# One 192-column product per tile spreads h, and the node-by-edge one-hot is compared from distances made by ScalarE

**Profiler page.** How to read it: one execution, slowest core, us unless ns; L and a number is a source line. 1 busy time by engine, 2 the same in 40 slices (tenths; PEclk the granted TensorE clock), 3 DMA queues, 4 the chain that set the end, 5 groups by cost and what they waited for, 6 DMA issues and landing times.

```text
span 2108.3 us, 45175 instructions
## 1 busy us (share of the span) xinstructions
PE 1263.7 (60%) x11423; PEld 1143.5 (54%) x11423; DVE 1280.1 (61%) x7378; ACT 1376.2 (65%) x3900; POOL 1576.4 (75%) x1670
## 2 busy tenths in 40 slices
PE   7676555656555664556655566565666556656555
PEld 6665545555544554555555555455555555545445
DVE  3786656566556665656665566565666555656555
ACT  3696666666666665666666666566666666666665
POOL 7777777777777777777777777777777777777774
PEclk8676665566566666655655655555565565556665
DMA  7333333333233332333333333333333333333331
GB/s 250 88 100 88 86 78 87 87 89 87 78 87 87 88 88 76 87 87 87 87 79 86 87 88 87 78 86 86 88 88 86 79 86 87 87 86 79 87 88 44
DMA packets 169471, 187.26 MB, mean 89 GB/s; under 512 B 126146, under 2 KB 126358, under 8 KB 169315
## 3 DMA queue, kind: packets, MB, share of 16 engines
q0 software_dynamic: 53152, 107.98, 20.0%
q1 hardware_dynamic: 114897, 76.96, 12.9%
q10 hardware_dynamic: 1266, 0.93, 0.1%
HBM read 175.64 MB, written 10.07 MB: 88 GB/s over the span
## 4 chain that ended last, share of the span: by engine, by line
POOL 70%; issue 24%; PE 3%; DVE 1%; POOLq 1%; DMA 1%; ACT 0%; ACTq 0%; DVEq 0%
POOL got L632 70%; PE ps_acc L991 1%; DMA batt_bc<-in_L_gnn_Watt_b 0%; POOLq L630 0%; PE ps_row L898 0%; PE ps_spare L898 0%; PE ps_spare L894 0%; PE ps_hd L945 0%; PE ps_hd L884 0%; PE ps_hot L930 0%; PE ps_row L894 0%; ACT weight L777 0%; POOLq L363 0%; DVE hx L1151 0%; PE ps_hd L874 0%
## 5 line engine op out<-in xcount | busy, mean ns | idle before, releaser
L632 POOL DMA_INDIRECT got<-table,src_i x1631 | 1546.0, 948 | 497.1 <-issue 496.8
L991 PE MATMUL ps_acc<-got,weight 128*128 128x65 f32 x3322 | 606.5, 339 | 7.5 <-ACT weight L777 7.1
L991 PEld LDWEIGHTS ps_acc<-got,weight 128*128 128x128 f32 x3322 | 564.4, 254 | 57.9 <-issue 31.9
L747 ACT ACTIVATE edge<-edge 128x256 f32<-128x256 f32 (+1 forms) x444 | 176.6, 399 | 628.0 <-DVE edge L1233 627.1
L1233 DVE TENSOR_TENSOR edge<-edge,got 128x256 f32<-128x256 f32 (+1 forms) x444 | 183.6, 414 | 599.7 <-DMA got<-table,src_i 522.3
L777 ACT ACTIVATE weight<-hot,arg 128x128 f32<-128x128 bf16 x1661 | 507.3, 386 | 41.7 <-DVE arg L1288 26.9
L957 PE MATMUL ps_row<-ident,part_max 128*1 128x128 f32 x222 | 64.5, 393 | 747.7 <-issue 743.7
L957 PEld LDWEIGHTS ps_row<-ident,part_max 128*1 128x1 f32 x222 | 12.6, 80 | 761.1 <-issue 761.1
L945 PEld LDWEIGHTS ps_hd<-h,hotT 128*128 128x128 bf16 x4983 | 292.4, 135 | 1.2 <-ACT hotT L730 1.2
L945 PE MATMUL ps_hd<-h,hotT 128*128 128x64 bf16 x4983 | 287.8, 242 | 0.9 <-DVE h L1213 0.9
L1244 DVE CUSTOM_DVE_ANT_0 edge<-edge,ps_hd 128x64 f32<-128x64 f32 x1661 | 266.3, 215 | 5.6 <-issue 5.1
(11 more groups left out here) (134 smaller groups left out, 1336.0 us busy)
## 6 DMA issues: line engine op xcount, KB each, us to landing
edge<-in_edge_attr SPq DMA_DIRECT2D x110, 480.0 KB
got<-table,src_i POOLq DMA_INDIRECT x1631, 2.5
table<-hx SPq DMA_DIRECT2D x12, 512.0 KB
hw<-table SPq DMA_DIRECT2D x111, 32.0 KB
xw<-in_x SPq DMA_DIRECT2D x111, 32.0 KB
out<-y_out SPq DMA_DIRECT2D x111, 32.0 KB
x_piece<-in_x SPq DMA_DIRECT2D x3, 768.0 KB, 6.0
row_i<-in_dst SPq DMA_DIRECT2D x110, 1.0 KB
```

What stands on the lines that cost most here:

```text
L632: pool.indirect_dma_start(got[b.four][:, g, 0:2 * D], None, table, bass.IndirectOffsetOnAxis(ap=src_i[b.four][:, g:g + 1], axis=0))\
L747: act.activation(edge[b.two][:, a:z, :], edge[b.two][:, a:z, :], ACT.Tanh).then_inc(tanh_done[c], 1)
L991: last = pe.matmul(a_sum, weight[:, g, :], got[b.four][:, g, D:2 * D + 1], start=(g == 0), stop=(g == tiles(b) - 1))
```

**Timings so far.**

| | before |
|---|---|
| time, median of 3 runs | 2110.61 us (2110.25 to 2110.66) |
| the profiled execution: time, span | 2110.11 us, 2108.3 us |
| GpSimd busy | 1576.4 us (75%) |
| ScalarE busy | 1376.2 us (65%) |
| VectorE busy | 1280.1 us (61%) |
| TensorE matmul busy | 1263.7 us (60%) |
| mean granted TensorE clock | 0.625 of full speed |
| chain of waits | GpSimd 70%, issue 24%, TensorE 3%, VectorE 1% |
| DMA moved | 187.26 MB, mean 89 GB/s |

**Computes.**

```python
h_trans = features @ Watt_w.T + Watt_b
h_src, h_dst = h_trans[src], h_trans[dst]
e_raw = jnp.sum(h_dst * jnp.tanh(h_src + e_r), axis=-1, keepdims=True)
e_ij = leaky_relu(e_raw * scaling)
max_score = segment_max(e_ij, dst)
exp_e = jnp.exp(e_ij - max_score[dst])
alpha = exp_e / (segment_sum(exp_e, dst)[dst] + 1e-09)
h_neigh = segment_sum(features[src] * alpha, dst)
h_out = leaky_relu((features + h_neigh) @ W1_w.T + W1_b + (features * h_neigh) @ W2_w.T + W2_b)
out = layernorm(features + h_out)
```

**Modification.**

`dst` of a window, with one id before it, is now loaded into all 128 partitions (`dst_all`) by one broadcast DMA in place of the short row load. ScalarE computes the absolute difference of each id and the partition's node number into `off` (bf16); VectorE compares it with zero, which gives `hotT` directly. The transposes of `hot` and their two PSUM copies are gone. One product with the three parts of h side by side (192 columns) writes three results to PSUM, two tiles a bank in four banks, and VectorE's dot runs over all three with a broadcast of the edge row, its elementwise output going to PSUM. The column `sel` is copied by VectorE from `hotT`. The products are issued by chunk rather than by piece (two chunks), and VectorE's order of adds and dots in the step is altered.

```diff
+        dst_all = [sb(f"dst_all{k}", [P, W + TILES + 1], I32) for k in range(2)]
+        off = [sb(f"off{p}", [P, 2 * CHUNK, P], BF16) for p in range(NP)]
+        node = [sb(f"node{k}", [P, 1]) for k in range(2)]
+        node_all = sb("node_all", [P, WINDOWS])
...
-        ps_hd = [bank(f"ps_hd{k}") for k in range(NP)]
-        ps_hot = [bank(f"ps_hot{k}", BF16) for k in range(NP)]
+        ps_hd = [bank(f"ps_hd{k}") for k in range(CHUNK)]
...
         def expanded(g):
 
-            k = g % (2 * CHUNK)
-            return ps_hd[g // (2 * CHUNK)][:, k * D:(k + 1) * D]
+            k = g % 2 * 3 * D
+            return ps_hd[g // 2 % CHUNK][:, k:k + 3 * D].rearrange("p (a d) -> p a d", d=D)
 
         def node_rows(t, b, a, z):
 
...
-            def load_row(b):
-
-                o = edge_at(b)
-                if b.known and b.n == 0:
-                    sp.dma_start(row_i[0][:, 2:ROW].rearrange("a (p e) -> a p e", e=2),
-                                 dst[TILES - 1:P * TILES - 1].rearrange("(a p g) -> a p g", a=1, g=TILES)[:, :, 0:2],
-                                 allow_slow_non_contiguous=True).then_inc(row_in[0], 16)
-                    sp.dma_start(row_i[0][:, 1:ROW + 1:ROW - 1],
-                                 dst[0:2 * (W - 1)].rearrange("(a e c) -> a e c", a=1, c=W - 1)[:, :, 0:1]
-                                 .rearrange("a e c -> a (e c)"),
-                                 allow_slow_non_contiguous=True).then_inc(row_in[0], 16)
-                    return
-                sp.dma_start(row_i[b.two][:, 0:ROW].rearrange("a (p e) -> a p e", e=2),
-                             dst[bass.ds(o - 1, tiles(b) * P)].rearrange("(a p g) -> a p g", a=1, g=tiles(b))[:, :, 0:2],
-                             allow_slow_non_contiguous=True).then_inc(row_in[b.two], 16)
-                sp.dma_start(row_i[b.two][:, ROW:ROW + 1], dst[bass.ds(o + tiles(b) * P - 1, 1)].rearrange("(a e) -> a e", a=1))\
-                    .then_inc(row_in[b.two], 16)
+            def load_dst_all(b):
+
+                first = 1 if b.known and b.n == 0 else 0
+                size = tiles(b) * P + 1 - first
+                sp.dma_start(dst_all[b.two][:, first:first + size],
+                             dst[bass.ds(edge_at(b) - 1 + first, size)].rearrange("(a w) -> a w", a=1)
+                             .to_broadcast([P, size])).then_inc(dst_all_in[b.two], 16)
 
...
+                    sp.wait_ge(off_set[NP - 1], ahead.n - 1)
+                    load_dst_all(ahead)
...
-            def copy_hot(b, p):
+            def offsets(b, p):
 
                 a, z = piece(b, p)
-                act.wait_ge(hot_ps[p], b.n + 1)
-                if follows(b, 2):
-
-                    act.wait_ge(hd_ready[p], b.n - 1)
-                ps = ps_hot[p][:, 0:(z - a) * P].rearrange("p (g e) -> p g e", e=P)
-                if p == NP - 1:
-                    if follows(b, BUFS):
-
-                        act.wait_ge(carry_ps, b.n - (BUFS - 1))
-                    act.activation(sel[b.four][:, :], ps[:, z - a - 1, P - 1:P], ACT.Copy, bias=1.0, scale=-1.0)
-                act.activation(hotT[b.two][:, a:z, :], ps, ACT.Copy, bias=1.0, scale=-1.0).then_inc(hot_sb[p], 1)
+                t = tiles(b)
+                if p == 0:
+                    act.wait_ge(dst_all_in[b.two], (b.twos + 1) * 16)
+                    act.wait_ge(node_set, b.n + 1)
+                if follows(b, 1):
+
+                    act.wait_ge(hotT_built[p], b.n)
+                ids = dst_all[b.two][:, 1:1 + t * P].rearrange("p (e g) -> p g e", g=t)
+                act.activation(off[p][:, 0:z - a, :], ids[:, a:z, :], ACT.Abs, bias=node[b.two][:, 0:1])\
+                    .then_inc(off_set[p], 1)
 
...
+                act.activation(row_here[k][:, :].rearrange("a (p e) -> a p e", e=2),
+                               dst_all[b.two][0:1, 0:(P + 1) * t].rearrange("a (p g) -> a p g", g=t)[:, :, 0:2],
+                               ACT.Copy, scale=FAR).then_inc(ids_set, 1)
 
...
-            def transpose_hot(b, p):
-                pe.wait_ge(hot_built[PIECE_CHUNKS[p][-1]], b.n + 1)
-                if follows(b, 1):
-                    pe.wait_ge(hot_sb[p], b.n)
-                for g in range(*piece(b, p)):
-                    k = g - piece(b, p)[0]
-                    last = pe.transpose(ps_hot[p][:, k * P:(k + 1) * P],
-                                        hot[b.four][:, g, :], ident16[:, :])
-                last.then_inc(hot_ps[p], 1)
-
-            def expand(b, p):
-
-                pe.wait_ge(hot_sb[p], b.n + 1)
-                if p == 0:
+            def expand(b, c):
+
+                pe.wait_ge(hotT_built[c // 2], b.n + 1)
+                if c == 0:
                     pe.wait_ge(h_mid, b.n + 1)
                     pe.wait_ge(h_low, b.n + 1)
-                if follows(b, 1):
-
-                    pe.wait_ge(scored[PIECE_CHUNKS[p][-1]], b.n)
-                for g in range(*piece(b, p)):
-                    for part in range(3):
-                        last = pe.matmul(expanded(g), hotT[b.two][:, g, :], h3[b.two][:, part, :],
-                                         start=(part == 0), stop=(part == 2))
-                last.then_inc(hd_ready[p], 1)
+                if c >= 2:
+                    pe.wait_ge(scored[c - 2], b.n + 1)
+                elif follows(b, 1):
+
+                    pe.wait_ge(scored[c + 2], b.n)
+                for g in range(*cols(b, c)):
+                    last = pe.matmul(expanded(g).rearrange("p a d -> p (a d)"), hotT[b.two][:, g, :],
+                                     h3[b.two][:, :, :].rearrange("p a d -> p (a d)"), start=True, stop=True)
+                last.then_inc(hd_ready[c], 1)
 
...
                 if exists(b):
                     expand(b, 0)
                     expand(b, 1)
-                if exists(nxt):
-                    transpose_hot(nxt, 0)
-                    transpose_hot(nxt, 1)
                 if exists(prev):
                     sum_edges(prev, 0)
                     sum_edges(prev, 1)
+                if exists(b):
+                    expand(b, 2)
                 if exists(before):
                     transpose_sum_prod(before)
                 if exists(prev) and carried(prev):
@@ -1031,6 +1021,7 @@
                 if exists(prev):
                     sum_edges(prev, 2)
                 if exists(b):
+                    expand(b, 3)
                     lay_rows(b)
                 if exists(prev):
                     sum_edges(prev, 3)
...
+                dve.tensor_scalar(node_all[:, :], base_all[:, 0:WINDOWS], number[:, 0:1], -1.0, ALU.add, ALU.mult)\
+                    .then_inc(node_all_set, 1)
...
+                dve.tensor_copy(node[b.two][:, :], column).then_inc(node_set, 1)
...
+            def mark_nodes(b, p):
+
+                a, z = piece(b, p)
+                if follows(b, 2):
+
+                    dve.wait_ge(consts, 5)
+                    dve.wait_ge(hd_ready[PIECE_CHUNKS[p][-1]], b.n - 1)
+                dve.wait_ge(off_set[p], b.n + 1)
+                dve.tensor_scalar(hotT[b.two][:, a:z, :], off[p][:, 0:z - a, :], 0.0, None, ALU.is_equal)\
+                    .then_inc(hotT_built[p], 1)
+
+            def take_last(b):
+
+                dve.wait_ge(hotT_built[NP - 1], b.n + 1)
+                if follows(b, BUFS):
+
+                    dve.wait_ge(carry_ps, b.n - (BUFS - 1))
+                dve.tensor_copy(sel[b.four][:, :], hotT[b.two][:, tiles(b) - 1, P - 1:P]).then_inc(sel_set, 1)
+
...
-                dve.wait_ge(hd_ready[c // 2], b.n + 1)
+                dve.wait_ge(hd_ready[c], b.n + 1)
                 for g in range(a, z):
                     last = dve.tensor_tensor_reduce(
-                        out=edge[b.two][:, g, :], in0=edge[b.two][:, g, :],
+                        out=expanded(g), in0=edge[b.two][:, g:g + 1, :].to_broadcast([P, 3, D]),
                         in1=expanded(g), scale=1.0, scalar=0.0,
...
                     split_h(nxt, 0)
                 if exists(b):
                     set_gaps(b)
+                    dot(b, 0)
                     add(b, 1)
-                    dot(b, 0)
+                if exists(nxt):
+                    mark_nodes(nxt, 0)
+                if exists(b):
+                    dot(b, 1)
                     add(b, 2)
-                    dot(b, 1)
                 if exists(nxt):
                     split_h(nxt, 1)
+                    mark_nodes(nxt, 1)
+                    take_last(nxt)
                 if exists(b):
                     add(b, 3)
                     dot(b, 2)
```

More of the change, by code:

```diff
@@ L159, in gnn_layer @@
         got = [sb(f"got{k}", [P, TILES, 2 * D + 1]) for k in range(BUFS)]
-        row_i = [sb(f"row_i{k}", [1, ROW + 1], I32) for k in range(2)]
         hw = [sb(f"hw{k}", [P, D]) for k in range(2)]
@@ L179, in gnn_layer @@
         from_last = [sb(f"from_last{k}", [P, TILES]) for k in range(2)]
-        row_here = [sb(f"row_here{k}", [1, ROW + 1]) for k in range(2)]
```

(50 more changed lines are left out.)

**Effect.** The edit cost 0.81% of the run time.

The changed kernel takes 2127.87 us (median of 7 runs, 2124.16 to 2133.11) against 2110.66 us before (8 runs, 2109.67 to 2112.45): 17 us more, a ratio of 1.0081 with a 95% interval of 1.0069 to 1.0093.

What follows compares the result with a forecast made beforehand. The prediction took GpSimd's gathers as the bound, about 2044 us plus head and tail within the 2110.6 us before; the change added about 1 us. It forecast 2112 us, with a range of 2107 to 2158 us.

Steps and rivals of the forecast that it cites:

- the likeliest case: Whole kernel: time within 0.2% of the kernel before, 2112 us, chance 0.54; faster had 0.08 and slower 0.38.
- rival: VectorE's long compares keep GpSimd from writing descriptors: 0.2 us for each of two in 109 windows, 44 us, 2155 us; slower 0.38.
- the sum: Whole kernel: 2110.6 us plus about 1 us, with GpSimd's instructions unchanged and head and tail changing by under 1 us.
- GpSimd sets the pace: GpSimd's 1631 gathers: 948 ns busy plus 305 ns between, 1.253 us a tile, about 2044 of 2110.6 us.
- The step that failed: VectorE's single-source SBUF operations: a 64-element scale takes 326 ns, hinting that it waits, but it did not stretch the gathers.
- VectorE's added work: VectorE, each window: dots 1.9 us, two compares at most 1.0 us each, copies 0.3; at most 4.2, fitting 5.0 of waits.
- ScalarE's distance passes: ScalarE: two distance passes replace two evictions of 950 ns with the same element count, taken as equal.
- The broadcast of dst: DMA, 0.98 MB a window: makes gathers land later, but four buffers absorb that.

**Why the prediction was right and wrong.**

The forecast was 2112 us as the likeliest case, with a range of 2107 to 2158 us, and 38% for slower. The time of 2127.9 us is inside the range, but the likeliest case, no change, did not come. The range reached that far only because its upper end was set by a rival, in which the new compares keep GpSimd from writing descriptors. That mechanism came, at a smaller size and with a second part, the adds, that the price left out. That the time fell inside so wide a range says little about the sum.

- GpSimd sets the pace with 1631 indirect gathers at 1.253 us each, and waits for no one. Right, also after: it waited 2.5 us in all for buffers. Therefore every nanosecond on a gather counts 1631 times, and 377.6 us more work on VectorE and 215.8 us more on ScalarE did not set the end by themselves.
- The step that failed is the judgement that VectorE's single-source SBUF instructions do not hold GpSimd up ("it did not stretch the gathers"). The prediction looked at a scale of 64 elements, a single-source SBUF instruction of VectorE, took its mean of 326 ns as a hint that it waits for something, and dismissed the other direction because the gathers' mean was not long. The scale was a poor guide: in the kernel before 26 gathers started under one, it ran on for at most 0.23 us past their start, and 25 of them were stretched by less than 0.03 us. The new compares are longer (416 ns for 314 in the median scale) and did stretch gathers. The harmlessness of VectorE's instructions held only for the moments at which VectorE's instructions fell in the kernel before. The adds began just behind a gather's start (277 of 444 in its first 0.25 us); gathers that did start under an add were stretched there as well, 72 of them by 5.2 us.
- **The main cause of the 17 us** is that GpSimd's gather, when it starts while VectorE runs certain instructions that work inside SBUF, is held until about the end of that instruction. The kinds that matter here are a single-source bf16 compare inside SBUF and an add of two SBUF tiles. The change adds 222 such compares, and fills VectorE so that its adds too fall across starts of gathers. In the trace after, 81 gathers lost 9.9 us to compares, and 100 lost 11.9 us to adds (5.2 us before). Two such compares a window, added alone to the kernel before, made it 0.70% slower (0.54 to 0.87%); the same compares against zeros in PSUM, 650 ns long in place of 411, changed it by 0.03% (-0.06 to 0.13%). In the changed kernel that PSUM form took the loss from 0.81% to 0.42%. So the compares' part is shown by runs. The adds' part is counted in the traces; no run changed the adds alone.
- The Trainium skill, SBUF — State Buffer, section "Who interferes with whom", says that VectorE and GpSimd share a pair of SBUF ports as an exclusive lock, that `tensor_scalar` can contend when it runs in a two-port mode, that an instruction with two SBUF inputs contends with a GpSimd instruction that reads SBUF, and that one with at most one SBUF input outside those modes does not contend. By these rules an add of two SBUF tiles can delay a gather, a compare inside SBUF can if it runs in such a mode (which no view shows), and a compare with one operand in PSUM cannot. The traces agree: 11.9 us under adds and 9.9 us under compares in SBUF in the changed kernel, and 0.4 us under 92 compares with one operand in PSUM. The same section also infers that `tensor_tensor` does not stall DMAs whose descriptors GpSimd writes; the gathers under adds were stretched all the same, and here the measurement decides.
- The rival, compares that hold GpSimd off, was priced at 0.2 us for each of 218 compares, 44 us. Mis-sized: only 81 gathers started under one of the 222 compares, at 0.12 us each, 9.9 us. What the price left out was the adds, which brought 6.7 us more than in the kernel before.
- VectorE's added work was put at up to 4.2 us a window and would fit in 5.0 us of waits. The sum was near (377.6 us busy over 111 windows is 3.4 us): a dot took 176 ns more (391 for 215) and not 124, a compare 416 ns and not up to 1000. It fitted, but "it fits" was taken to mean that it costs nothing. With three narrow products and the narrow dot for each tile back, and all else of the change kept, the kernel took 2120.1 us, 0.48% above the kernel before in place of 0.81%.
- ScalarE's distance passes were taken as equal to the evictions of 950 ns that they replace. They took 1908 ns on average. That alone is 1.9 us more a window on ScalarE; whether it moved the end was not isolated.
- The broadcast of dst, 0.98 MB a window, was said to be absorbed by the buffers. Nearly right: put alone into the kernel before it made 2114.7 us of 2112.6 (0.14%, 0.04 to 0.23%), with gathers of 948 ns.
- With the compares against PSUM and the narrow dots together 0.30% (0.18 to 0.43%) of the 0.81% stays. Part of it is that gathers are stretched more under adds (74 gathers and 8.7 us in the trace, 72 and 5.2 us before). The rest, between the broadcast, the slower distance passes and the altered order of VectorE's work, is open.

**What to carry to other kernels.**

Where GpSimd's gathers set the pace, price each VectorE instruction that works inside SBUF by whether a gather can start under it and not by VectorE's idle time; with an operand in PSUM a compare was longer here and cost the kernel nothing that could be measured. Slack on an engine off the critical path can also hold its instructions in phase with the pacing one, and using it up moves them. Before calling a kind of instruction harmless, look for the few places where it meets the critical instruction's start, since a mean over the kernel before shows only the phases that occurred there.

**What the runs showed of the hardware.**

With two compares inside SBUF a window added to the kernel before, a gather under way was not disturbed by a compare that began after its start (81 cases, 0.005 us each). A gather that started under one was stretched by 0.09 us where the compare ran on for 0.20 to 0.25 us past that start, and by 0.24 us where it ran on for 0.35 to 0.40 us: the overlap less about 0.13 us. Where the compare had begun at nearly the same time as the gather, there was no stretch (0.001 us). Adds of two SBUF tiles did the same in the kernel before: those that ended 0.30 to 0.35 us past a gather's start stretched it by 0.20 us (7 cases).

The hold works the other way too, at one place in a gather. In the kernel before, the 9 scales of 64 elements that began 0.43 to 0.62 us after a gather's start all ended 0.96 or 0.97 us after it and took 344 to 531 ns, where the median is 314 ns:

```profile
724.87 0.94 POOL L632 DMA_INDIRECT got<-table,src_i  x1 [0.30 <-issue]
725.30 0.53 DVE L1350 TENSOR_SCALAR y_out<-y_new,mean_var,rstd 128x64 f32<-128x64 f32 x1
```

In the changed kernel, 11 of the 14 compares that began 0.54 to 0.65 us into a gather took 507 to 653 ns, where the median is 418 ns. VectorE is not the bottleneck, so this cost no time of its own here.

ScalarE's Abs over int32 read with a step of 15 elements took 1908 ns for up to 1024 elements, where a bf16 copy of the same count out of PSUM took 950 ns; what of that is the type and what the step was not tried.

The mean granted TensorE clock was 0.508 or 0.509 in the profiled execution of every kernel without the transposes, and 0.625 to 0.642 in those with them. In the changed kernel that is close to the lower of the two levels (1.2 of 2.4 GHz) for nearly the whole time: the granted clock was 0.50 from 60 to 2070 us. The float32 matmuls of the weighted sums rose with it from 339 to 420 ns. TensorE was busy for 93.9 us more although it did 6440 matmuls in place of 11423; it is off the path, and GpSimd's waits for its buffers were 2.5 us in all.
